# Session scoring after a two-layer graph sum: item rows of 512 B are gathered, and the w1 product is made per session position

### What is the reference?

```python
h = E
acc = E
for _ in range(LAYERS):                      # 2
    h = _l2norm(spmm(h))                     # segment_sum(adj_val * h[adj_col], adj_row)
    acc = acc + h
graph_item_embs = acc / (LAYERS + 1)
hidden = graph_item_embs[items]
seq_hidden = jnp.take_along_axis(hidden, alias_inputs[..., None], axis=1)
hs = jnp.sum(seq_hidden * mask, axis=1) / jnp.sum(mask, axis=1)
nh = jnp.tanh(jnp.concatenate([pos_b, seq_hidden], axis=-1) @ w1)
nh = jax.nn.sigmoid(nh @ glu1_w.T + glu1_b + (hs @ glu2_w.T)[:, None, :])
beta = nh @ w2 * mask
sess_emb = jnp.sum(beta * seq_hidden, axis=1)
select = W_K * _l2norm(sess_emb)
scores = select @ _l2norm(graph_item_embs).T
```

### What was edited?

Layer 2 no longer transposes g and multiplies it by w1, and stores g alone: 512 B an item. The session gathers bring 512 B rows. Each session quad is transposed (PE), copied from PSUM to the second half of its buffer (ACT), multiplied by w1 (PE, one product over the whole quad, one slot behind the transpose), and then goes to tanh as before. The gathers wait only for the stores of g.

```diff
-    gm_dram = nc.dram_tensor("gm_scratch", (NROWS, 2 * D), F32, kind="Internal").ap()
+    g_dram = nc.dram_tensor("g_scratch", (NROWS, D), F32, kind="Internal").ap()
...
                 sp.wait_ge(n_add, q + 2)
-                sp.dma_start(rows_of(gm_dram, q, n)[:, :, 0:D], hrow[:, 0:n, :]).then_inc(g_stored, 16)
-                sp.wait_ge(q_mrow, q + 2)
-                sp.dma_start(rows_of(gm_dram, q, n)[:, :, D:2 * D], mrow[:, 0:n, :]).then_inc(m_stored, 16)
+                sp.dma_start(rows_of(g_dram, q, n), hrow[:, 0:n, :]).then_inc(g_stored, 16)
...
             pool.wait_ge(g_stored, 16 * (QUADS + 1))
-            pool.wait_ge(m_stored, 16 * (QUADS + 1))
...
                 for l in range(L):
-                    gather(seqs[h][:, l, :, :].rearrange("p c d -> p (c d)"), gm_dram, cidx[:, b, l:l + 1],
-                           got[h][l // QB])
+                    gather(seqs[h][:, l, 0, :], g_dram, cidx[:, b, l:l + 1], got[h][l // QB])
...
             def item_rows(q, n, layer):
                 if layer:
-                    pe.wait_ge(q_mrow, q + 1)
+                    pe.wait_ge(n_h, q + QUADS)
...
-            def total_columns(q, i, n):
-                pe.wait_ge(n_add, q + 2)
-                for b in range(n):
-                    last = tr(pt[1][:, b * P:(b + 1) * P], hrow[:, b, :], ident[:, :])
-                last.then_inc(q_T, 1)
-
-            def total_products(q, i, n):
-                pe.wait_ge(q_cp, q + 1)
-                for b in range(n):
-                    last = mm(pt[0][:, b * D:(b + 1) * D], quadT[:, b * P:(b + 1) * P], w1_sb[:, 1, :],
-                              start=True, stop=True)
-                last.then_inc(q_m, 1)
...
             def batch_quad(b, t):
                 c = b * LQ + t
                 pe.wait_ge(got[b % 2][t], 16 * len(positions(t)) * (b // 2 + 1))
-                if c >= 2:
-                    pe.wait_ge(s_nh, c - 1)
+                if c:
+                    pe.wait_ge(s_gT, c)
                 for x, l in enumerate(positions(t)):
-                    last = tr(pt[c % 2][:, x * P:(x + 1) * P], seqs[b % 2][:, l, 1, :], ident[:, :])
+                    last = tr(pt[0][:, x * P:(x + 1) * P], seqs[b % 2][:, l, 0, :], ident[:, :])
                 last.then_inc(s_T, 1)
+
+            def project_quad(b, t):
+                c = b * LQ + t
+                n = len(positions(t))
+                pe.wait_ge(s_gT, c + 1)
+                if c:
+                    pe.wait_ge(s_nh, c)
+                mm(blocks(pt[1], n), w1_sb[:, 1, :], seqs[b % 2][:, t * QB:t * QB + n, 1, :],
+                   start=True, stop=True).then_inc(s_m, 1)
...
             for b in range(-1, NBATCH):
                 for t in range(LQ):
+                    if t and b + 1 < NBATCH:
+                        project_quad(b + 1, t - 1)
                     if b >= 0:
...
                         batch_quad(b + 1, t)
+                        if t == LQ - 1:
+                            project_quad(b + 1, t)
...
             def total_norms(q, i, n):
-                act.wait_ge(q_T, q + 1)
-                nc.scalar.copy(quadT[:, 0:n * P], pt[1][:, 0:n * P]).then_inc(q_cp, 1)
                 act.wait_ge(n_add, q + 2)
+                act.wait_ge(q_gT, q + 1)
...
+            def column_quad(b, t):
+                n = len(positions(t))
+                act.wait_ge(s_T, b * LQ + t + 1)
+                nc.scalar.copy(seqs[b % 2][:, t * QB:t * QB + n, 1, :], blocks(pt[0], n)).then_inc(s_gT, 1)
+
             def tanh_quad(b, t):
-                c = b * LQ + t
-                act.wait_ge(s_T, c + 1)
+                act.wait_ge(s_m, b * LQ + t + 1)
                 for x, l in enumerate(positions(t)):
-                    last = nc.scalar.activation(seqs[b % 2][:, l, 1, :], pt[c % 2][:, x * P:(x + 1) * P],
+                    last = nc.scalar.activation(seqs[b % 2][:, l, 1, :], pt[1][:, x * P:(x + 1) * P],
                                                 ACT.Tanh, bias=pw[:, L - 1 - l:L - l])
...
             for b in range(-1, NBATCH):
                 for t in range(LQ):
+                    if t and b + 1 < NBATCH:
+                        tanh_quad(b + 1, t - 1)
                     if b >= 0:
...
-                        tanh_quad(b + 1, t)
+                        column_quad(b + 1, t)
+                        if t == LQ - 1:
+                            tanh_quad(b + 1, t)
...
-                dve.wait_ge(q_m, q + 2)
-                dve.wait_ge(m_stored, q * 16 + 16)
-                v.tensor_copy(mrow[:, 0:n, :], blocks(pt[0], n)).then_inc(q_mrow, 1)
```

More of the change, by code:

```diff
@@ L171, in session_graph_scores @@
         grow = take(QR).rearrange("p (b d) -> p b d", d=D)
-        mrow = take(QR).rearrange("p (b d) -> p b d", d=D)
+        take(QR)
         shared = take(SHARED)
@@ L319, in session_graph_scores @@
         q_g = sem("q_g")
-        q_T = sem("q_T")
         q_gT = sem("q_gT")
-        q_cp = sem("q_cp")
         q_split = sem("q_split")
-        q_m = sem("q_m")
-        q_mrow = sem("q_mrow")
-        m_stored = sem("m_stored")
         quad_done = sem("quad_done")
@@ L330, in session_graph_scores @@
         s_T = sem("s_T")
+        s_gT = sem("s_gT")
+        s_m = sem("s_m")
         s_nh = sem("s_nh")
@@ L851, in weights @@
                 mm(py[0][:, 3 * P:3 * P + L], w1_sb[:, 0, :], posT[:, :], start=True, stop=True).then_inc(wt_ps, 1)
-            QUAD_UNITS = {"rows": (3, 12), "total": (6, 15), "products": (8, 17), "unit": (10, 19)}
+            QUAD_UNITS = {"rows": (3, 12), "unit": (8, 17)}
             def quad_steps(ready, layer, i, u):
@@ L858, in quad_steps @@
                         quad_step(pe, ready, i, (first_rows, second_rows)[layer], layer == 0)
[L859 to L865, removed]
+                    if layer and QUAD_UNITS["unit"][x] == u:
+                        quad_step(pe, ready, i, unit_columns, True)
             def alone(layer):
@@ L913, in _ @@
                 slow_sums(layer)
-                finish_quads(pe, (first_rows,) if layer == 0 else
-                             (second_rows, total_columns, total_products, unit_columns))
+                finish_quads(pe, (first_rows,) if layer == 0 else (second_rows, unit_columns))
             def batch_quad(b, t):
@@ L1067, in item_columns @@
                     act.wait_ge(quad_done, QUADS + 1)
-                    act.wait_ge(q_m, q + 1)
                 else:
@@ L1090, in total_norms @@
             def total_norms(q, i, n):
-                act.wait_ge(q_T, q + 1)
-                nc.scalar.copy(quadT[:, 0:n * P], pt[1][:, 0:n * P]).then_inc(q_cp, 1)
                 act.wait_ge(n_add, q + 2)
+                act.wait_ge(q_gT, q + 1)
                 norms(lambda b: hrow[:, b, :], lambda b: grow[:, b, :], 1, n, q_ss, q + 1, q_root)
-            QUAD_UNITS = {"columns": (2, 11), "norms": (4, 13), "total": (7, 16)}
+            QUAD_UNITS = {"columns": (2, 11), "norms": (4, 13), "total": (6, 15)}
             def quad_steps(ready, layer, i, u):
@@ L1232, in _ @@
             for s in (sl_group, quad_done, seq_free[0], seq_free[1], dist_done, oh_ready, brow_ready, bsummed, n_add,
-                      q_m, q_mrow):
+                      q_gT):
                 dve.sem_inc(s, 1)
-            for s in (h_stored, g_stored, m_stored):
+            for s in (h_stored, g_stored):
                 dve.sem_inc(s, 16)
@@ L1560, in unit_rows @@
                                        ).then_inc(q_g, 1)
-                dve.wait_ge(q_m, q + 2)
-                dve.wait_ge(m_stored, q * 16 + 16)
-                v.tensor_copy(mrow[:, 0:n, :], blocks(pt[0], n)).then_inc(q_mrow, 1)
             def split_units(q, i, n):
-                dve.wait_ge(q_gT, q + 1)
+                dve.wait_ge(q_gT, q + 2)
                 high, low = (accT[:, bass.ds(q * QR + x * (QR // 2), n * P // 2)].bitcast(F16) for x in range(2))
@@ L1573, in split_units @@
                 dve.wait_ge(q_split, q * 2 + 2)
-                dve.wait_ge(q_mrow, q + 2)
                 dve.sem_inc(quad_done, 1)
-            QUAD_UNITS = {"rows": (5, 14), "unit": (9, 18), "split": (12, 20)}
+            QUAD_UNITS = {"rows": (5, 14), "unit": (7, 16), "split": (10, 19)}
             def quad_steps(ready, layer, i, u):
```

### Where does the old version spend its time?

One profiled execution on the slowest core, in us unless ns is written; L12 is line 12 of the kernel. 1 busy time (PEld: TensorE's weight loads), 2 busy tenths in 40 slices (PEclk: granted clock), 3 DMA queues, 4 the chain that ended last, 5 costly groups with the idle time before them and its releaser, 6 DMA issues.

```text
span 3075.8 us, 99261 instructions
## 1 busy us (share of the span) xinstructions
PE 2643.0 (86%) x36527; PEld 2239.5 (73%) x36528; DVE 2156.4 (70%) x7090; ACT 1645.5 (53%) x3593; POOL 2083.2 (68%) x2040
## 2 busy tenths in 40 slices
PE   4899999999999999998599999999999999716677
PEld 3778888888888888887378887888887888614344
DVE  5788888888788788885357777777776676515555
ACT  1355555555555555556057666666676666513444
POOL 6777776777677676774677777777776777277630
PEclk8899999999899999999599999999999999856778
DMA  7421111112111111111522222222222222188994
GB/s 137 67 55 47 47 47 49 47 47 51 45 47 50 46 48 48 48 48 41 143 54 78 72 65 75 68 72 73 65 74 63 72 74 64 53 89 95 157 151 187
DMA packets 201720, 219.81 MB, mean 71 GB/s; under 512 B 103896, under 2 KB 155186, under 8 KB 201234
## 3 DMA queue, kind: packets, MB, share of 16 engines
q0 software_dynamic: 68224, 146.21, 24.0%
q1 hardware_dynamic: 133010, 67.11, 7.9%
HBM read 168.30 MB, written 44.87 MB: 69 GB/s over the span
## 4 chain that ended last, share of the span: by engine, by line
PE 52%; DVE 15%; POOL 10%; issue 9%; ACT 9%; DMA 3%; DVEq 1%; SPq 0%; ACTq 0%; POOLq 0%
PE py L728 17%; PE win L707 9%; PE win L740 8%; POOL arena L625 7%; PE pt L766 6%; PE py L740 5%; DVE stages L1358 5%; ACT arena L1038 4%; POOL gnat L625 3%; DVE arena L1336 2%; PE pm L717 2%; ACT stages L1032 2%; DVE temps L1400 2%; DMA gnat<-gm_scratch,cidx 2%; ACT temps L1055 1%
## 5 line engine op out<-in xcount | busy, mean ns | idle before, releaser
L625 POOL DMA_INDIRECT arena<-in_L_rec_E,idx_ring x916 | 1007.2, 1100 | 422.2 <-issue 259.7
L1358 DVE TENSOR_SCALAR stages<-arena,stages 128x128 f32<-128x128 f32 x2700 | 769.5, 365 | 499.7 <-PE win L740 292.2
L625 POOL DMA_INDIRECT arena<-h_scratch,idx_ring x916 | 883.0, 964 | 329.7 <-issue 308.6
L728 PE MATMUL py<-gnat,arena 128*32 128x128 f32 x21600 | 767.7, 281 | 88.8 <-ACT arena L1038 76.3
L728 PEld LDWEIGHTS py<-gnat,arena 128*32 128x32 f32 x21600 | 557.5, 111 | 192.6 <-ACT arena L1038 132.8
L1025 ACT ACTIVATE arena<-pm,stages 128x512 f16<-128x512 f32 (+1 forms) x756 | 484.3, 641 | 285.0 <-PE pm L717 250.9
L740 PE MATMUL win<-stages 128*128 128x128 f32 x3600 | 545.3, 293 | 47.9 <-DVE stages L1358 46.9
L1032 ACT COPY stages<-py 128x512 f32<-128x512 f32 (+1 forms) x756 | 407.5, 539 | 295.5 <-PE py L728 228.4
L740 PEld LDWEIGHTS win<-stages 128*128 128x128 f32 x3600 | 449.2, 194 | 153.3 <-issue 129.7
L1336 DVE TENSOR_SCALAR arena<-arena 128x128 f32<-128x128 f32 x1840 | 497.2, 363 | 74.5 <-PE win L707 46.9
L1038 ACT ACTIVATE arena<-arena,stages 128x512 f32<-128x512 f16 (+1 forms) x756 | 513.3, 679 | 0.1
(11 more groups left out here) (213 smaller groups left out, 2215.1 us busy)
## 6 DMA issues: line engine op xcount, KB each, us to landing
scores<-stages SPq DMA_DIRECT2D x24, 768.0 KB, 21.5
arena<-in_L_rec_E,idx_ring POOLq DMA_INDIRECT x916
arena<-h_scratch,idx_ring POOLq DMA_INDIRECT x916
gm_scratch<-temps SPq DMA_DIRECT2D x48, 256.0 KB
h_scratch<-temps SPq DMA_DIRECT2D x24, 256.0 KB, 2.4
small<-in_L_rec_E SPq DMA_DIRECT2D x24, 256.0 KB
scores<-arena SPq DMA_DIRECT2D x8, 768.0 KB, 4.2
arena<-gm_scratch,cidx POOLq DMA_INDIRECT x100, 15.7
```

The costliest lines, as they stand in the source:

```text
L625: nc.gpsimd.indirect_dma_start(dst, None, src, bass.IndirectOffsetOnAxis(ap=index, axis=0)).then_inc(s, 16)
L728: last = mm(brow_ps[at, c * D:(c + 1) * D], oh[:, c * P + j * TILE:c * P + (j + 1) * TILE], gnat_b[:, min(b % CH * LANES + j, BLK - 1), :] ...
L1358: v.tensor_scalar(bsel[:, u % 2, c, :], iota, brow[:, at], bval[:, at], ALU.is_equal, ALU.mult).then_inc(bsel_ready, 1)
```

### How fast was the old version?

| | |
|---|---|
| time, median of 3 (range) | 3074.27 us (3071.09 to 3077.01) |
| profiled execution, its own time | 3077.62 us |
| its span | 3075.8 us |
| busy: PE, PEld, DVE, ACT, POOL | 86%, 73%, 70%, 53%, 68% |
| DMA bytes, mean rate | 219.81 MB, 71 GB/s |

### What was predicted before the run?

It took layer 2 as near TensorE's and GpSimd's limits and the sessions as bound by their gathers on the DMA. Sum: 3074 - 17 - 5 - 49 = 3003 us, range 2975 to 3035.

### What happened to the run time?

New time over old: 0.9935, so faster.

The changed kernel takes 3055.46 us (median of five runs, 3048.73 to 3060.51) against 3074.86 us for the kernel before, measured beside it: a ratio of 0.9935, 95% interval 0.9917 to 0.9952, so 15 to 26 us faster. The traced execution took 3051.62 us, its span is 3049.8 us.

A forecast was written before the change was run, and what follows sets the result against it.

The forecast's parts named there:

- 22 of its 71 us: Layer 2 and its end: -17 us from the gathers' slack and -5 us in the last quads.
- 49 us were expected: Session stage: from 381 us to 332, with 10 us charged for the added work.
- the forecast's frame: Session stage: 250 us of gathers, 69 behind the last landing, 3 for a quad's longer chain: 322 us.
- the step that failed: Session gathers: a 1 KB gather keeps the DMA far busier than 512 B, share 0.92 against layer 2's 0.27.
- the landing waits: Session stage: waits of 35.8 and 48.9 us for rows already issued would go, the DMA having time to spare.
- The tail behind the last landing: End of the session stage: work from the last landing at 3007 us to the end at 3076 stays, 69 us.
- charged 10 us: Session stage: a product and a copy for each of 52 quads nearly fill TensorE, adding 10 us.
- strongest way to slower: Sessions: transpose, copy, product, tanh order makes low-clock TensorE limit three batches, some 25 us each: 3085 us; slower 0.04.
- -17 us: Layer 2 while gathers are issued: only their slack returns, 702 x 0.03 or 22 us, taken as -17.
- -5 us: Layer 2's last quads: copy, product and second store, whose landing starts the session gathers, fall away, -5 us.

### Why was the prediction wrong?

The forecast was 3003 us (2975 to 3035), 71 us faster; measured was 3055, 19 us faster, outside the range. The direction held, through layer 2, from which the forecast had only 22 of its 71 us. The runs that part the causes were made beside the kernel before at 3065 to 3066 us; "by the ratios" is the difference of two kernels' ratios to it.

**The main cause of the measured outcome.** All of the gain comes from layer 2 and its end, 32 us in the traces, and the session stage, from which 49 us were expected, gave nothing back: 380.9 us before, 383.8 after (about 13 us longer if the medians are taken, -19 + 32). Two things settled that, and a kernel with 512 B rows but without the added copy and product parts them. Halving the row shortened the stage by only 17.4 us (10 by the ratios, with layer 2's 32 us taken off), since what holds the DMA engines is repeated reads of one row and not bytes. And the copy and product added for each session quad cost 20.3 us (22 by the ratios, give or take 11), which took it back.

Where neither stands in the way, the forecast's frame is right. It took the stage as 200 gathers at 1.25 us, 250 us, and 69 us behind the last landing: 319. With the indices spread over the table and no copy and product in the sessions, the stage was 319.2 us long, with rows of 1 KB and of 512 B alike.

**The gathers: the step that failed.** The prediction compared the DMA share of 0.92 at 1 KB a row in the sessions with 0.27 at 512 B in layer 2, took the difference for an effect of size, and so let the landing waits go with the bytes. The two gathers differed in a second thing, in which rows they ask for. With the session indices spread over the table, and nothing else changed, the kernel before fell from 3065 to 3010 us and its DMA share from 0.92 to 0.36, at 1 KB a row; the changed kernel's share fell from 0.91 to 0.18 and its landing time from 15.6 to 2.5 us. So the share in the session stage was set by which rows are asked for: 79% of the session positions fall on one row, the last of the table. As an estimate from the windows at 2700 to 2740 us (share x 16 engines x 40 us, over the rows gathered): 144 ns a row at 1 KB and 138 ns at 512 B with the inputs' indices, 55 and 27 ns with spread ones. The premise could have been doubted before any run: 1 KB rows in the sessions kept the DMA more than three times as busy as the 512 B rows of layer 2 did, at nearly the same rate, where bytes explain a factor of 2.

**The landing waits did not go, they moved.** The prediction took 35.8 and 48.9 us of waiting off the chain. In the changed kernel the gathers still fill the DMA, and the score stores of the batches before, which share it, come out late instead: the chain goes 28.9 and 40.2 us through them. With these stores cut to 128 columns for three batches the kernel took 3019 us, 25 us less by the ratios. With the stores whole and the indices spread, a store of 768 KB issued between 2700 and 2950 us landed in 3.7 us in the median, where it took 29.7 us beside the gathers of the repeated row. The Trainium skill (DMA: Bandwidth & Descriptors, "Queues, rings and completion order") says that each DMA engine goes round its queues a whole packet at a time; that would put slow gather packets ahead of store packets, and the two landing times agree with it as far as they go. No run here shows the single turns.

**The tail behind the last landing.** It was to stay 69 us. What stays is the time behind the start of the last transpose of a gathered quad: 62 us in the kernel before, 63 in the changed one, 61 with the product left out and indices spread. The landing comes before it only as far as the engines have kept up. In the kernel before they waited for it, and the last transpose started 6 us after the landing. In the changed kernel the last gather is issued at 2927.5 us and lands by 2971 us at the latest (43 us is the longest landing of all), and the last transpose starts at 2986.9 us: at least 16 us later, with TensorE and ScalarE still at the work before it in their order. So the end is at least 79 us behind the landing.

**The added copy and product: charged 10 us, measured 22.** With the indices spread, so that the DMA is out of the way, they cost 33 us by the ratios, give or take 10, and 54 by the traces. The prediction priced the work against TensorE's free time and came out near full, but had no term for the place. Heading each slot, the product makes TensorE wait for a copy that ScalarE has only just been given, and then ScalarE waits for the product, while both have other work behind it in their fixed order. Moving product and tanh behind the other work of the slot, with spread indices, took the kernel from 3021 to 3001 us (19 us by the ratios, give or take 13), and TensorE's wait for the copy from 39 to 20 us. With the inputs' own indices this move was not tried. The prediction's strongest way to slower named this sequence, and overpriced it: 25 us a batch for three batches, where the whole of it is 22.

**Layer 2: right in kind, undersized behind the last gather.** Expected were -17 us while gathers are issued, and -5 us behind them; measured were -11.1 and -20.9. GpSimd issued a gather each 1.27 us on average instead of each 1.28. What it got back is the time that it stood waiting for ScalarE's copy of the indices, 21.1 us before and 4.3 after, and some of that was lost again elsewhere. The missed term is TensorE's lag. Its last products for the sums end 24 us after the last gather's issue in the kernel before and 10 us after it in the changed one (24 to 25 us in the two traces with the old layer 2, 9 to 11 in the six with the new one). From those products to the first session gather it is 27.5 us before and 21.0 after, which is the -5 of the forecast. That the lag is due to the quads' products and transposes in TensorE's order is read from the two kernels, which differ in layer 2 in little else; no run takes them out one by one. Work taken from an engine that trails another speeds up the leader only a little; most of it comes back where the leader has stopped.

### What carries over to other kernels?

Before an indirect gather is priced by bytes, look at its indices: count how many rows of one gather are the same, and compare cost per row between two gathers of the same size. When a wait for landing is to be removed, ask what else shares the DMA and will be waited for next. A step that needs a hand-over between two engines and back is priced by where it stands in their order; put the consumer behind other work, not at the head of the slot.

### What did the runs show of the hardware that was not expected?

- Gathers of 128 rows, of which about 100 are one row of DRAM, hold the DMA engines 138 to 144 ns a row, for 512 B and for 1 KB alike; with rows spread over a 6.4 MB table it is 27 ns for 512 B, and 55 ns for 1 KB over 12.8 MB. These are estimates from the windows at 2700 to 2740 us, averages over all rows of a gather. The Trainium skill (HBM Reference, "Latency") gives an HBM access as 0.2 us on average and 2 us under high load; no run here times a single access. Why repeated rows cost more stays open: a gather with all 128 rows alike was not tried, nor one that repeats another row than the table's last.
- Two traces of like work got another TensorE clock. In 2743 to 2773 us, with the stage started at 2653 us in both, the spread-index kernel had TensorE 28.0 of 30 us busy at clock 0.50 (74 matmuls), the one with small stores 25.5 us at 0.92 (126 matmuls). It goes with the time of an execution too: the changed kernel with spread indices took 3027.6 us at a mean clock of 0.922 and 3016.9 us at 0.927. Why one trace rose earlier, and whether the clock makes the 11 us, stays open.
